# A gnn kernel's node stage with banks opened ahead, one chain of statistics for two batches, and a reordered turn to the edges

### What does this kernel compute?

```python
import jax, jax.numpy as jnp
# x (100000, 128) f32, src and dst (25000,) i32 sorted by dst, edge_attr_50 (25000, 50) f32
def reference(x, src, dst, edge_attr, w1, b1, w2, b2, lin_w, lin_b):
    h = jnp.maximum(_layernorm(x, axis=-1), 0.0)
    W = jax.nn.relu(edge_attr @ w1 + b1) @ w2 + b2
    messages = W * h[dst]
    agg = jax.ops.segment_sum(messages, src, num_segments=h.shape[0])
    return x + (h + agg) @ lin_w + lin_b
```

### What was edited?

Seven things are changed. The statistics run three batches ahead and the loads five (`AHEAD`). One chain of ten small operations serves two batches, on 32 columns instead of 16, and is started in every even batch and finished in the next odd one; before the loop the first step makes the statistics of batches 2 and 3. The four `tensor_tensor` operations of the chain become `scalar_tensor_tensor`. The product that adds lin_b now opens every bank, two banks at a time and ahead of the quads, instead of closing the even banks and opening the odd ones. At the turn the statistics of the first four edge groups are made in the node steps LAST-2 and LAST-1 instead of among the work of the last batch. The message of group 1 is made ahead of its targets and of the statistics of group 4, and the product of group 2 is made in its own step instead of in the next.

What is left out of the diff ("...") only follows the new places of the statistics and chains on POOL, ACT and in the edge stage.

```diff
--- before.py
+++ after.py
@@ -30,7 +30,7 @@
 BATCH = 16
 QUADS = BATCH // QUAD
 XSLOTS = 6
-AHEAD = 4
+AHEAD = 5
 GSLOTS = 3
 EPS = 1e-5
 IN_FLIGHT = 3
@@ -99,8 +99,8 @@
         xs = sb("xs", [P, XSLOTS, BATCH, D])
         hn = sb("hn", [P, QUADS, QUAD, D])
         hT = sb("hT", [P, QUADS, QUAD * P])
-        stat = sb("stat", [P, XSLOTS, BATCH, 6])
-        chain = sb("chain", [P, XSLOTS, 8, BATCH])
+        stat = sb("stat", [P, XSLOTS // 2, 2 * BATCH, 6])
+        chain = sb("chain", [P, XSLOTS // 2, 8, 2 * BATCH])
         xdst = sb("xdst", [P, ET, D])
 
 
@@ -241,7 +241,20 @@
         STORES = [16 * uses(s) for s in range(XSLOTS)]
         STORES[LAST % XSLOTS] += 16 * (QUADS - 1)
         LOOP = 2 * RING
-        PAIR0 = 2
+        EDGE_CHAIN = 1
+
+
+        def chain_no(i, s):
+
+            return i * (XSLOTS // 2) + s // 2 + 1
+
+        def chain_of(b):
+
+            return b if b < 2 else chain_no(0, b)
+
+        def column(s, t):
+
+            return s % 2 * BATCH + t
 
 
         @block.sync
@@ -267,6 +280,7 @@
             load(0, 1)
             load(0, 2)
             load(0, 3)
+            load(0, 4)
             sp.dma_start(src_i[:, :], src_cols).then_inc(e_loaded, 16)
             sp.dma_start(w1_sb[:, :], w1).then_inc(e_loaded, 16)
             sp.dma_start(w2_sb[:, :], w2).then_inc(e_loaded, 16)
...
@@ -463,28 +478,20 @@
                     last = nc.tensor.transpose(ps[:, q, k * P:(k + 1) * P], hn[:, q, k, :], ident[:, :])
                 last.then_inc(turned[q], 1)
 
-            def bias(b, q, opens):
-                if opens and (not isinstance(b, int) or b):
-                    pe.wait_ge(added[q], b)
-                if isinstance(b, int) and b == LAST and q == QUADS - 1:
-                    pe.wait_ge(clash_ready, 1)
-                return nc.tensor.matmul(ps[:, QUADS + q, :], ones3[:, :],
-                                        lb_sel[:, :, :].rearrange("p t f -> p (t f)"),
-                                        start=opens, stop=not opens, skip_group_check=True)
+            def open_banks(b, q):
+
+                for k in range(q, q + 2):
+                    if not isinstance(b, int) or b:
+                        pe.wait_ge(added[k], b)
+                    nc.tensor.matmul(ps[:, QUADS + k, :], ones3[:, :], lb_sel[:, :, :].rearrange("p t f -> p (t f)"),
+                                     start=True, stop=False, skip_group_check=True)
 
             def lin(b, q):
                 pe.wait_ge(relu_done[q], b + 1)
-                if q % 2 == 0 and (not isinstance(b, int) or b):
-                    pe.wait_ge(added[q], b)
                 for k in range(QUAD):
                     last = nc.tensor.matmul(ps[:, QUADS + q, k * P:(k + 1) * P], hT[:, q, k * P:(k + 1) * P],
-                                            lw_sb[:, :], start=(q % 2 == 0 and k == 0), stop=(q % 2 == 1 and k == QUAD - 1),
-                                            skip_group_check=True)
-                if q % 2 == 0:
-                    bias(b, q, False).then_inc(lin_done[q], 1)
-                    bias(b, q + 1, True)
-                else:
-                    last.then_inc(lin_done[q], 1)
+                                            lw_sb[:, :], start=False, stop=(k == QUAD - 1), skip_group_check=True)
+                last.then_inc(lin_done[q], 1)
 
             def z(g, gm):
                 pe.wait_ge(attr_loaded[gm], 16 * (g // RING + 1) if isinstance(g, int) else 4 * (g - gm) + 16)
@@ -500,23 +507,28 @@
                 lin(b, 0)
                 turn(b, 3)
                 lin(b, 1)
+                open_banks(b, 2)
                 turn(b + 1, 0)
                 lin(b, 2)
                 turn(b + 1, 1)
                 lin(b, 3)
-
+                open_banks(b + 1, 0)
+
+            pe.wait_ge(lin_b_ready, QUAD - 1)
+            open_banks(0, 0)
             turn(0, 0)
             turn(0, 1)
-            pe.wait_ge(lin_b_ready, QUAD - 1)
             pe.wait_ge(loaded, PREP)
             lin(0, 0)
             turn(0, 2)
             lin(0, 1)
+            open_banks(0, 2)
             turn(0, 3)
             turn(1, 0)
             lin(0, 2)
             turn(1, 1)
             lin(0, 3)
+            open_banks(1, 0)
             with pe.Fori(0, ROUNDS) as i:
                 for b in range(1, XSLOTS + 1):
                     node_step(i * XSLOTS + b)
@@ -559,7 +571,7 @@
                     pe.wait_ge(msg_ready, g)
                 nc.tensor.matmul(ps[:, 1, :], w2_sb[:, :], z_sb[:, gm % 2, :], start=True, stop=True).then_inc(w_done, 1)
 
-            def edge_step(g, gm, more, lin_before=True):
+            def edge_step(g, gm, more, lin_before=True, lin_own=False):
                 turn_edges(g, gm)
                 if more:
                     z(g + 1, (gm + 1) % RING)
@@ -568,6 +580,8 @@
                     e_lin(g - 1, (gm + RING - 1) % RING)
                 if more:
                     rows(g + 1, (gm + 1) % RING)
+                if lin_own:
+                    e_lin(g, gm)
 
 
             pe.wait_ge(e_loaded, E_PREP)
@@ -587,6 +601,8 @@
             turn(LAST, 3)
             e_lin(0, 0)
             lin(LAST, 1)
+            pe.wait_ge(clash_ready, 1)
+            open_banks(LAST, 2)
             lin(LAST, 2)
             pe.wait_ge(added[0], NB)
             pe.wait_ge(added[1], NB)
@@ -601,7 +617,7 @@
             pe.wait_ge(added[3], NB)
             rows(2, 2)
             for g in range(2, RING + 2):
-                edge_step(g, g % RING, True, g > 2)
+                edge_step(g, g % RING, True, g > 3, g == 2)
             with pe.Fori(0, (NG - 9) // RING) as i:
                 for g in range(RING + 2, 2 * RING + 2):
                     edge_step(i * RING + g, g % RING, True)
...
@@ -751,8 +766,10 @@
                 if more:
                     relu_z(g + 1, (gm + 1) % 2)
                     e_norm(g + 1, (gm + 1) % RING)
-                if g > 2:
+                if g > 3:
                     y_rows(g - 1)
+                elif g == 2:
+                    y_rows(2)
                 if root_n:
                     e_root(pair + 1, ((gm + 2) % RING) // 2, root_n)
 
@@ -828,9 +845,12 @@
                 c = lambda r: chain[:, h, r, lo:lo + n]
 
                 def halves():
-                    nc.vector.tensor_tensor(c(1), st[:, :, 1], st[:, :, 4], ALU.subtract).then_inc(done, 1)
-                    nc.vector.tensor_tensor(c(2), st[:, :, 2], st[:, :, 5], ALU.add).then_inc(done, 1)
-                    nc.vector.tensor_tensor(c(0), st[:, :, 1], st[:, :, 4], ALU.add).then_inc(done, 1)
+                    nc.vector.scalar_tensor_tensor(out=c(1), in0=st[:, :, 1], scalar=1.0, in1=st[:, :, 4],
+                                                   op0=ALU.mult, op1=ALU.subtract).then_inc(done, 1)
+                    nc.vector.scalar_tensor_tensor(out=c(2), in0=st[:, :, 2], scalar=1.0, in1=st[:, :, 5],
+                                                   op0=ALU.mult, op1=ALU.add).then_inc(done, 1)
+                    nc.vector.scalar_tensor_tensor(out=c(0), in0=st[:, :, 1], scalar=1.0, in1=st[:, :, 4],
+                                                   op0=ALU.mult, op1=ALU.add).then_inc(done, 1)
 
                 def between():
                     after(1)
@@ -850,7 +870,8 @@
 
                 def newton1():
                     after(5)
-                    nc.vector.tensor_tensor(c(2), c(1), c(1), ALU.mult).then_inc(done, 1)
+                    nc.vector.scalar_tensor_tensor(out=c(2), in0=c(1), scalar=1.0, in1=c(1),
+                                                   op0=ALU.mult, op1=ALU.mult).then_inc(done, 1)
 
                 def newton2():
                     after(6)
@@ -877,52 +898,94 @@
             def bn(s, *tiles):
 
                 for t in tiles:
-                    ins = nc.vector.bn_stats(stat[:, s, t, :], xs[:, s, t, :])
+                    ins = nc.vector.bn_stats(stat[:, s // 2, column(s, t), :], xs[:, s, t, :])
                     if t == BATCH - 1:
                         ins.then_inc(stats_ready, 1)
 
-            def node_step(i, s, first, bn_more, instead=None, first_edge_steps=None):
+            def pair_steps(i, s, n=2 * BATCH):
+                return chain_steps(n, s // 2, chain_no(i, s), chain_step, var_ready, sd_ready, rstd_ready)
+
+            def node_step(i, s, instead=None):
+
 
                 b = i * XSLOTS + s
-                s1, s2 = (s + 1) % XSLOTS, (s + 2) % XSLOTS
+                i1, s1 = i + (s + 1) // XSLOTS, (s + 1) % XSLOTS
+                i2, s2 = i + (s + 2) // XSLOTS, (s + 2) % XSLOTS
+                i3, s3 = i + (s + 3) // XSLOTS, (s + 3) % XSLOTS
+                before_last = (XSLOTS * ROUNDS + 4, XSLOTS * ROUNDS + 5)
+                ends = isinstance(b, int) and b in before_last
 
                 def stats(*tiles):
-                    if bn_more:
-                        bn(s2, *tiles)
+                    if instead is None:
+                        bn(s3, *tiles)
```

(207 more changed lines are left out.)

2 lines of the change are left out of this document (1 added, 1 removed).

### Where does the old version spend its time?

How to read it: one execution, slowest core, us unless ns; L and a number is a source line. 1 busy time by engine, 2 the same in 40 slices (tenths; PEclk the granted TensorE clock), 3 DMA queues, 4 the chain that set the end, 5 groups by cost and what they waited for, 6 DMA issues and landing times.

```text
span 741.2 us, 14415 instructions
## 1 busy us (share of the span) xinstructions
PE 555.4 (75%) x3647; PEld 413.8 (56%) x3647; DVE 566.3 (76%) x2578; ACT 481.0 (65%) x1155; POOL 612.7 (83%) x651
## 2 busy tenths in 40 slices
PE   3999999999999999999899999999999300000000
PEld 3778887887888888888556655656656200000000
DVE  8999999999999999999799999999999400000001
ACT  5898898999999999999577777777777000000000
POOL 4888888888888888888578888888888888888884
PEclk9999999999999999999999999999999655555555
DMA  8799999999999999995666666667666544434432
GB/s 315 261 333 332 337 343 329 348 335 343 333 343 337 335 348 335 333 349 193 168 107 116 115 115 116 123 115 123 115 115 109 73 35 36 35 35 35 35 32 21
DMA packets 79308, 147.41 MB, mean 199 GB/s; under 512 B 9624, under 2 KB 60493, under 8 KB 66991
## 3 DMA queue, kind: packets, MB, share of 16 engines
q1 hardware_dynamic: 44574, 121.26, 46.7%
q0 software_dynamic: 34704, 25.85, 25.0%
HBM read 69.67 MB, written 77.40 MB: 198 GB/s over the span
## 4 chain that ended last, share of the span: by engine, by line
PE 49%; DVE 18%; POOL 17%; issue 10%; ACT 2%; DMA 2%; DVEq 1%; SPq 0%; POOLq 0%; ACTq 0%
PE ps L480 22%; POOL out_dram L409 17%; PE ps L463 14%; DVE eqs L986 7%; PE ps L471 6%; DVE stat L969 3%; PE ps L495 2%; PE ps L560 2%; PE ps L544 2%; DVE stat L880 2%; DMA out_dram<-xdst,sidx 1%; ACT hne L714 1%; DVE xs L1012 1%; PE ps L553 1%; DVE xs L875 1%
## 5 line engine op out<-in xcount | busy, mean ns | idle before, releaser
L409 POOL DMA_INDIRECT out_dram<-xdst,sidx x196 | 304.7, 1554 | 67.7 <-issue 53.1
L661 ACT ACTIVATE hn<-xs,chain 128x128 f32<-128x128 f32 x539 | 232.0, 486 | 2.3 <-DVE chain L867 2.3
L372 POOL DMA_INDIRECT xdst<-x_dram,dst_i x196 | 192.0, 979 | 33.0 <-issue 33.0
L480 PE MATMUL ps<-lw_sb,hT 128*128 128x128 f32 x1568 | 212.0, 278 | 0.0
L480 PEld LDWEIGHTS ps<-lw_sb,hT 128*128 128x128 f32 x1568 | 191.0, 192 | 3.8 <-issue 0.8
L880 DVE BATCH_NORM_STATS2 stat<-xs 128x6 f32<-128x128 f32 x776 | 176.8, 274 | 0.0
L875 DVE TENSOR_TENSOR xs<-ps,xs 128x512 f32<-128x512 f32 x196 | 134.1, 684 | 6.0 <-PE ps L480 1.1
L463 PE MATMUL ps<-ident,hn 128*128 128x128 f32 x784 | 126.7, 284 | 12.9 <-ACT hn L661 12.1
L366 POOL TENSOR_SCALAR hn<-xs,chain 128x128 f32<-128x128 f32 x245 | 110.6, 455 | 16.3 <-DVE chain L867 8.8
L463 PEld LDWEIGHTS ps<-ident,hn 128*128 128x128 f32 x784 | 85.3, 142 | 63.1 <-issue 52.2
L986 DVE SCALAR_TENSOR_TENSOR eqs<-ps,srcg,before 128x384 bf16<-128x384 f32 x192 | 114.3, 606 | 0.1
(11 more groups left out here) (112 smaller groups left out, 517.6 us busy)
## 6 DMA issues: line engine op xcount, KB each, us to landing
xs<-x_dram SPq DMA_DIRECT2D x48, 1024.0 KB, 7.4
out_dram<-xs SPq DMA_DIRECT2D x48, 1024.0 KB, 5.2
y_dram<-xdst SPq DMA_DIRECT2D x49, 256.0 KB, 2.6
xs<-attr_t_dram SPq DMA_DIRECT2D x49, 100.0 KB
xdst<-x_dram,dst_i POOLq DMA_INDIRECT x196
out_dram<-xdst,sidx POOLq DMA_INDIRECT x196
xs<-x_dram SPq DMA_DIRECT2D x2, 512.0 KB, 4.5
out_dram<-xs SPq DMA_DIRECT2D x4, 256.0 KB
```

The source lines that it names most:

```text
L372: nc.gpsimd.indirect_dma_start(xdst[:, t, :], None, x, bass.IndirectOffsetOnAxis(ap=dst_i[:, t:t + 1], axis=0)).then_inc(gathered_early if ...
L409: nc.gpsimd.indirect_dma_start(out, bass.IndirectOffsetOnAxis(ap=sidx[:, t:t + 1], axis=0), xdst[:, t, :], None, compute_op=ALU.add).then_ ...
L480: last = nc.tensor.matmul(ps[:, QUADS + q, k * P:(k + 1) * P], hT[:, q, k * P:(k + 1) * P], lw_sb[:, :], start=(q % 2 == 0 and k == 0), st ...
L661: last = nc.scalar.activation(hn[:, q, k, :], xs[:, s, t, :], ACT.Identity, bias=chain[:, s, 7, t:t + 1], scale=chain[:, s, 6, t:t + 1])
```

### How fast was the old version?

| | before |
|---|---|
| time, median of 3 (lowest to highest) | 744.32 us (743.77 to 745.16) |
| time of the profiled execution | 742.87 us |
| its span | 741.2 us |
| PE busy | 555.4 us (75%) |
| DVE busy | 566.3 us (76%) |
| ACT busy | 481.0 us (65%) |
| POOL busy | 612.7 us (83%) |
| 196 gathers on POOL (L372) | 192.0 us |
| 245 normalizing operations on POOL (L366) | 110.6 us |
| 196 scatters on POOL (L409) | 304.7 us, 67.7 us idle before them: 53.1 us in 174 times by issue, 9.7 us in 6 times by ACT's rows (L745), of which 5.24 us before the first scatter, at 360.11 us |

### Faster or slower?

Slower: a run takes 15.0% more time than it did.

The changed kernel takes 856.8 us (median of 5, 853.14 to 859.13) against 745.16 us (median of 5, 743.77 to 745.27): a ratio of 1.1498 with a 95% interval of 1.1469 to 1.1526, 15% slower.

What follows compares the result with a forecast made beforehand. It took POOL to bound the node stage, which hardly gets shorter; 744.3 us plus 1.2 for the later first scatter less 2.9 at the turn gave 742.6 us, between 739.8 and 745.4 us.

Steps and rivals of the forecast that it cites:

- late start: Start of the node stage: 16 more statistics ahead of batch 2's shift delay it 2.8 us, 1.2 us at the first scatter.
- strongest rival: First scatter and turn: the late start arrives in full and group 1 keeps its wait, giving 745.5 us; no separate chance.
- only run up to POOL: Node stage: DVE, ACT and PE are relieved but POOL keeps its work, so the stage hardly gets shorter.
- gain at the turn: Turn to the edge stage: message 1 and group 2's product come sooner, cutting waits of 1.66 and 1.86 us; 2.9 us saved.
- won back by PE and ACT: Before the first scatter: PE and ACT lag behind POOL and, relieved, may recover about 1.6 us of the late start.

### Why was the prediction wrong?

**What it said.** It took POOL for the limit of the node stage, left that stage at 6.97 us a batch, added 1.2 us for a late start, took off 2.9 us at the turn and came to 742.6 us, between 739.8 and 745.4 us; its own strongest rival, 745.5 us, lay just outside. Measured were 856.8 us against 745.16 us.

**The step that failed.** The prediction had DVE, ACT and PE "only run up to POOL" and so kept the node stage at its length, without asking whether x would still be there in time. No term of its sum and no rival spoke of a transfer. After the change the chain that ended last is 41% store of node batches, and the last gather starts 113.1 us later.

**The main cause.** The kernel has six slots for x. With loads five ahead, the next load goes into the slot whose store was issued last. SyncE's program waits until that store has landed, issues the load, and only then the next store: in the trace a store lands at 212.64 us, the load is issued at 212.80 us and the next store at 213.40 us. That store now goes 0.6 us behind the load and lands after 8.9 us (median), where it took 5.2 us when it went first. So each store waits for the one before it, in a loop of 9.5 to 9.8 us a batch where 6.97 us had been enough, and SyncE waited 348.7 us in 42 batches for stores to land. With the loads five ahead in the kernel before and nothing else changed, it took 851.76 us against 742.1 us. That shows that the five loads ahead alone produce a loss of this size. With the stores taken out of SyncE's program and issued by ScalarE, the changed kernel took 776.17 us, which shows that the order on SyncE is what made most of it. In the trace of the changed kernel the wait for the store stands on SyncE, ahead of its load (L264), and the next store was issued only behind it.

**A second cause behind the first.** Putting the loads back to four ahead in the changed kernel didn't help: 844.36 us. The statistics of a batch now run three batches ahead, and with four loads ahead the load of that x is issued only one batch earlier; in that kernel's trace load (7.1 us), the work up to the addition (1 to 2 us) and two issues make 8.4 to 9.7 us a batch. With stores issued by ScalarE and loads five ahead the loop on SyncE is cut, but 34 us against 742.1 us are left. In that trace DVE stood 40.2 us for loads of x, where a slot's store and load took up to 15.6 us of the 13.9 us that two batches give; ScalarE stood 32.1 us for additions that its stores now waited for. How the 34 us divide between the two was not measured. So, in both orders that were tried, the statistics three ahead and six slots don't fit together at 6.97 us a batch. The two losses don't add up: 851.76 us with the five loads alone, 844.36 us with the rest alone, 856.8 us with both; that the longer loop hides the shorter one is a reading of these times, not shown by a run.

**It was not bandwidth.** From 60 to 340 us the DMA share fell from 0.92 to 0.74 and the rate from 335 to 242 GB/s. The DMA engines were emptier, not fuller: the issue of the transfers was late. Nor was it TensorE: its granted clock fell to a mean of 0.89 in this stretch (1.00 before), while PE had gone from 279.6 to 226.8 us busy and stood 32.4 us for ACT's normalized rows and 20.7 us for DVE's additions. In the kernel before with only its loads five ahead it was 0.93 and the time nearly the same, 851.76 us. No kernel was run to part the clock from the waits, but the loop on SyncE has no PE in it and gives the period by itself.

**What could have been read before.** The page of the kernel before has the landing times, 5.2 us for a store and 7.4 us for a load, and its trace a DMA share of 0.92. A load of 1 MB at 335 GB/s, the rate of its trace from 60 to 340 us, is an estimated 3.1 us; set ahead of the store it moves the landing from 5.2 to an estimated 8.3 us, and with 0.6 us of issue the loop is 8.9 us, already 1.9 us over 6.97. Over 42 batches that is an estimated 80 us. The same page gave the second loop: 7.4 us of load in one batch of 6.97 us.

**What held.** The late start of batch 2 was put at 2.8 us, from 16 more statistics on DVE ahead of its shift; POOL waited 2.99 us there. The gain at the turn was put at 2.9 us from two waits of POOL. With only the opened banks, the reordered turn and the new form of four small operations, and with loads, statistics and one chain a batch as before, the median fell by 2.1 us and the trace was 2.7 us shorter. That this is near 2.9 us is luck: the two waits gave only 1.56 us, and 1.15 us came from an earlier first scatter, which the prediction counted apart. For that it had put 1.6 us, won back by PE and ACT once relieved, a figure for which it gave no row; in this kernel the time from the last gather to the first scatter fell from 6.19 to 4.47 us. That POOL sets the pace of the node stage fits that version too, in which it waited for nobody from 60 to 340 us; but DVE was busy there for 278.6 of the 280 us, and in the kernel before PE for 279.6, so that POOL alone bounds the stage is not shown. Either way it says nothing about the kernel after, where POOL waited 127.4 us ahead of its normalizing operations.

**What stays open.** The wait of 0.70 us ahead of the first scatter of group 2 has no releaser in the profile, where 0.3 us is usual. What the shared chain is worth by itself, with the statistics two ahead, wasn't tried, nor were more than six slots for x.

### What carries over to other kernels?

When a change moves how far ahead loads run, first work out the slot's way: the number of slots less the loads ahead is the number of batches in which a store has to land, and the batches from load to first use are the time in which a load has to land. Put the landing times of the page beside the period, and write down the order in which one queue waits and issues: here a wait for a landing ahead of the next store made each store wait for the one before it, and a pair of transfers that had come every 6.97 us came every 9.55 to 9.82 us. Nor does an engine that is full before the change show the limit after it: POOL waited for no other engine from 60 to 360 us before, and 120.6 us for DVE's chain after, when x came late.

### What did the runs show of the hardware?

Of a store and a load of 1 MB issued about 0.6 us apart, each took longer from issue to landing in these runs when it went second (medians). With both issued by SyncE, on one queue (q1, 121.26 MB): store first in the kernel before, 5.2 us for the store and 7.4 us for the load, and with the loads four ahead in the changed kernel, 4.9 and 7.1 us; load first in the changed kernel, 8.9 us for the store and 6.5 us for the load, and with the loads five ahead alone, 9.1 and 6.5 us. A long store was seen with two queues as well. In the kernel whose stores ScalarE issues, these have a queue of their own (q10, 49.29 MB, beside q1, 71.97 MB), and a store issued just behind a load took 9.08 us (SyncE's and ScalarE's issues, then the chain):

```profile
226.17 0.33 SPq L264 DMA_DIRECT2D xs<-x_dram  x1
...
226.44 0.34 ACTq L704 DMA_DIRECT2D out_dram<-xs  x1
```
```profile
226.44 9.08 DMA out_dram<-xs
```

That load landed after 7.0 us and the store 0.27 us behind it after 9.1 us; the next store, at 234.42 us with no load issued in the 8 us ahead of it, landed after 4.5 us.

TensorE's granted clock was 0.89 to 0.94 from 60 to 340 us in the four kernels whose PE was busy for 226.8 to 262.0 of the 280 us, and 1.00 in the two with 273.9 and 279.6 us. It was 1.00 in the kernel before with PE 279.6 us busy, and a mean of 0.89 in the changed kernel with 226.8 us busy; in the kernel before with only its loads five ahead it was 0.93 with 227.8 us busy, so the busy time alone does not give it. The fall comes in short stretches: from 150 to 250 us the changed kernel's clock fell four times from 1.00 to 0.50, for about 3 to 7 us each. From 215 to 218 us the granted clock was 0.50, from 208 to 210 us 1.00 and from 218 to 220 us 0.98. From 214 to 215 us it was 0.83. Before it fell, PE had stood for DVE until 211.61 us and for ACT until 213.30 us. A group of eight weight loads of lin_w took 0.97 us at 208.70 us and 1.82 us at 215.63 us:

```profile
208.70 0.97 PEld L492 LDWEIGHTS ps<-lw_sb,hT 128*128 128x128 f32 x8
...
213.30 0.66 PE L478 MATMUL ps<-ident,hn 128*128 128x128 f32 x4 [1.30 <-ACT hn L679]
...
215.63 1.82 PEld L492 LDWEIGHTS ps<-lw_sb,hT 128*128 128x128 f32 x8
```
